# Two-layer cross-attention and expert kernel: expert rows returned inside the second attention, its first key work done in the experts' block, and the last norm split over three engines

## What was changed

Experts 0 no longer reads its rows back: it loads the first two contexts early, and after its last matmul TensorE turns both and projects the keys of batch 0, with three ScalarE copies. The sparse attention issues the read of the expert rows in three pieces (columns 0 to 1, 2 to 3, 4 to 15); VectorE adds the first two and GpSimd the third, VectorE takes the statistics piece by piece, and keys and queries are stored and stacked separately. In the last norm VectorE sums the first pair of columns itself, and for the first three of the four groups ScalarE does the scaling and GpSimd the last addition.

```diff
 # attention(), sparse only
+            first_tiles = (0, QT, 2 * QT, NT)
+            back = c.w1[:, 0:NT * D].rearrange("p (t d) -> p t d", d=D)
 @block.sync
+            def return_rows():
+                for p in range(2):
+                    sp.wait_ge(c.y_out[p], 16 * ((tiles + 1 - p) // 2))
+                for n in range(3):
+                    lo, hi = first_tiles[n:n + 2]
+                    sp.dma_start(back[:, lo:hi, :], c.results[lo * P:hi * P, :].rearrange("(t p) d -> p t d", p=P)
+                                 ).then_inc(s["back"][n], 16)
...
-            for b in range(2):
-                load(b, b)
+            if sparse:
+                return_rows()
...
-            store_parts(0)
-            stack(0, 0, 0)
-            stack(0, 0, 1)
+                store_part(0, 1)                       # keys
+                stack_first(1, slice(0, H), "k_first")
+                store_part(0, 0)                       # queries
+                stack_first(0, slice(0, H // 2), "stack_lo")
+                stack_first(0, slice(H // 2, H), "stack_hi")
+                sp.wait_ge(s["k_first"], SLOTS * 16)
             store_parts(1)
             stack(1, 1, 0)
             max_rows(0, 0)
 @block.gpsimd
-                split(0)
-                split(1)
+                pool.wait_ge(s["back"][2], 16)
+                pool.wait_ge(s["q_parts"], 1)
+                for t in range(2 * QT, NT, QT):
+                    nc.gpsimd.tensor_tensor(c.x[:, t:t + QT, :], c.x[:, t:t + QT, :], back[:, t:t + QT, :], ALU.add).then_inc(s["pairs"], 1)
 @block.scalar
-            act.wait_ge(s["eps"], 1)
-            nc.scalar.activation(rstd[:, :], c.mv[:, :, 1], ACT.Sqrt).then_inc(s["root"], 1)
-            prep_first(0)
-            prep_first(1)
+                high(0, 1, kf, s["kf"], s["k_sent"], s["k_hi"])
+                middle(0, 1, kf, s["k_rest"], s["k_mid"])
                 act.wait_ge(s["cst"], 2)
+                v_out(0, 0)
+                root(0)
+                x_first(0)
+                root(1)
+                k_high(1)
+                q_high(0)
+                middle(1, 1, kf, s["k_rest"], s["k_mid"])
+                middle(0, 0, qf, s["q_rest"], s["q_mid"])
+                x_first(1)
+                q_high(1)
+                middle(1, 0, qf, s["q_rest"], s["q_mid"])
+                root(2)
                 act.wait_ge(s["times"], 2)
-                v_out(0, 0)
 @block.vector
+            def take(n):
+                lo, hi = first_tiles[n:n + 2]
+                if n < 2:
+                    dve.wait_ge(s["back"][n], 16)
+                    nc.vector.tensor_tensor(c.x[:, lo:hi, :], c.x[:, lo:hi, :], back[:, lo:hi, :], ALU.add).then_inc(s["added"], 1)
+                    dve.wait_ge(s["added"], n + 1)
+                for t in range(lo, hi):
+                    if n == 2 and t % QT == 0:
+                        dve.wait_ge(s["pairs"], (t - lo) // QT + 1)
+                    nc.vector.bn_stats(c.stat[:, t, :], c.x[:, t, :]).then_inc(s["stat"], 1)
...
-            inverse_deviations(nc, dve, s, c, rstd[:, :], newton[:, :])
-            norm_tokens(0)
-            norm_tokens(1)
+                k_rest(0); k_low(0)
+                take(0); deviations(0); norm_tokens(0)
+                take(1); deviations(1); norm_tokens(1)
+                k_rest(1); q_rest(0); k_low(1); q_low(0); q_rest(1); q_low(1)
+                take(2); deviations(2)
                 # then, as before: the constants `times`, and maximum(0, n) for the 16 heads
 @block.tensor
-            for b in range(2):
-                turn_x(b)
-                turn_c(b, b)
-                queries(b)
-                keys(b, b)
-            values(0, 0, 2)
+                values(0, 0, 1)
+                pe.wait_ge(s["cT"], 2)
+                pe.wait_ge(s["v"], 2)
+                keys(1, 1)
+                turn_x_first(0)
+                queries(0)
+                turn_x_first(1)
+                queries(1)
 # mixture(), layer 0: end of the block
-                for n in range(NT // GROUP):
-                    load_back(sp, 0, n, GROUP)
-                    # and on VectorE per group of 4 columns: the add to c.x and four bn_stats
+                # TensorE: turn both contexts, project the keys of batch 0; ScalarE: copies to cT[0], cT[1], kf
 # mixture(), layer 1: last norm
 @block.gpsimd
+                for n in range(NT // UNIT - 2):
+                    pair = slice(n * UNIT, (n + 1) * UNIT)
+                    pool.wait_ge(s["scaled"], UNIT * (n + 1))
+                    nc.gpsimd.tensor_tensor(c.x[:, pair, :], xn[:, pair, :], c.x[:, pair, :], ALU.add).then_inc(s["z"], 1)
 @block.scalar
+                    if n == NT // GROUP - 1:
+                        break
+                    act.wait_ge(s["rstd2"], 4 * (n + 1))
+                    act.wait_ge(s["centred"], GROUP * (n + 1))
+                    for t in range(n * GROUP, (n + 1) * GROUP):
+                        nc.scalar.activation(xn[:, t, :], xn[:, t, :], ACT.Copy, scale=rstd2[:, t:t + 1]).then_inc(s["scaled"], 1)
 @block.vector
+                if n < NT // GROUP - 1:
+                    return                             # finish(): the last step is left to the two others
...
+            dve.wait_ge(s["back"][0], 16 * K)
+            nc.vector.tensor_tensor(xn[:, 0:UNIT, :], back[:, 0, 0:UNIT, :], back[:, 1, 0:UNIT, :], ALU.add).then_inc(s["summed"], 1)
```

More of the change, by code:

```diff
@@ L308, in sb @@
             return st.enter_context(nc.sbuf_tensor(f"a{layer}_{name}", shape, dt))
-        ctx_sb = [sb(f"ctx{p}", [P, QT, D], F32) for p in range(2)]
+        ctx_sb = c.ctx_sb if sparse else [sb(f"ctx{p}", [P, QT, D], F32) for p in range(2)]
         rstd, newton = sb("rstd", [P, NT], F32), sb("newton", [P, NT], F32)
         xn = sb("xn", [P, QT, D], F32)
-        xT, cT = sb("xT", [P, KT, S], F32), [sb(f"cT{p}", [P, KT, S], F32) for p in range(2)]
-        qf, kf = sb("qf", [P, KT, S], F32), sb("kf", [P, KT, S], F32)
+        xT, qf = sb("xT", [P, KT, S], F32), sb("qf", [P, KT, S], F32)
+        cT = c.cT if sparse else [sb(f"cT{p}", [P, KT, S], F32) for p in range(2)]
+        kf = c.kf if sparse else sb("kf", [P, KT, S], F32)
         parts = [sb(f"parts{n}", [P, 3, KT, S], BF16) for n in range(2)]
@@ L343, in attention, with stacked @@
         s["ctx"] = [nc.alloc_semaphore(f"a{layer}_ctx{p}") for p in range(2)]
+        if sparse:
+            s.update(c.ahead)
         s["fall"] = [nc.alloc_semaphore(f"a{layer}_fall{p}") for p in range(2)]
+        s["back"] = [nc.alloc_semaphore(f"a{layer}_back{n}") for n in range(3)]
         ps_s, ps_st, ps_o = c.ps[:, 0:2, :], c.ps[:, 2:4, :], c.ps[:, 4:6, :]
         M0, M1 = c.ps[:, 6, :], c.ps[:, 7, :]
-        STACKED = 2 * SLOTS * 16
+        def stacked(b):
+            return 2 * SLOTS * 16 * b - sparse * SLOTS * 16
         number = (2, 2, 1, 0, 2, 0, 2, 2, 3, 2) if sparse else (4, 2, 0, 2, 3, 0, 2, 0, 2, 1)
@@ L404, in store_parts @@
             def store_parts(b):
-                left, ready = counts(STACKED * b, b + 1)
+                left, ready = counts(stacked(b), b + 1)
                 if later(b):
@@ L433, in max_rows, with store_part, stack_first @@
                     sp.dma_start(qs[p][row:row + NC, :, :], mp[0:NC * H, a, :]).then_inc(s["m_rows"], 16)
-            for b in range(2):
-                load(b, b)
+            def return_rows():
+                tiles = expert_tiles(ins, 0)
+                for p in range(2):
[4 more added lines that the diff above has]
+                                 ).then_inc(s["back"][n], 16)
+            def store_part(b, n):
+                sp.wait_ge(s[("q_parts", "k_parts")[n]], b + 1)
+                sp.dma_start(c.parts_dram[n].rearrange("a (t p) q -> p a t q", p=P), parts[n][:, :, :, :]
+                             ).then_inc(s[("q_sent", "k_sent")[n]], 16)
+            def stack_first(n, heads, done):
+                dst, order, stored = ((qs[0], Q_PART, "q_sent"), (ks[0], K_PART, "k_sent"))[n]
+                sp.wait_ge(s[stored], 16)
+                for slot, part in enumerate(order):
+                    sp.dma_start(dst[slot * DK:(slot + 1) * DK, heads, :],
+                                 c.parts_dram[n, part].rearrange("(h d) q -> d h q", d=DK)[:, heads, :]).then_inc(s[done], 16)
+            if sparse:
+                return_rows()
+            else:
+                for b in range(2):
+                    load(b, b)
             sp.wait_ge(s["mark"], 3 if sparse else 2)
@@ L443, in _ @@
                                  ).then_inc(s["kmark"], 16)
-            store_parts(0)
-            stack(0, 0, 0)
-            stack(0, 0, 1)
+            if sparse:
+                store_part(0, 1)
[4 more added lines that the diff above has]
+                sp.wait_ge(s["k_first"], SLOTS * 16)
+            else:
+                store_parts(0)
+                stack(0, 0, 0)
+                stack(0, 0, 1)
             store_parts(1)
```

(161 more changed lines are left out.)

3 lines of the change are left out of this document (2 added, 1 removed).

## The computation

```python
x = x + L0_xattn(layernorm(x), ctx, ctx, mask)   # dense attention, masked keys, biases, softmax
x = x + L0_ffn(layernorm(x))                     # 4 experts of width 1024, gelu, top 1 by argmax of the gate
x = x + L1_xattn(layernorm(x), ctx, ctx)         # blocks of 64 x 64: softmax inside each block pair of a fixed list,
                                                 # the block outputs are summed per query block
x = x + L1_ffn(layernorm(x))                     # 8 experts of width 512, relu, top 2 by softmax of the two logits

def L1_ffn(x, Wg, bg, W1, b1, W2, b2, gamma, beta):
    topk_vals, topk_idx = top_k(x @ Wg + bg, 2)
    w = softmax(topk_vals)
    h = relu(einsum("bsd,edf->bsef", x, W1) + b1)
    eo = einsum("bsef,efd->bsed", h, W2) + b2
    y = sum(take(eo, topk_idx) * w) + x
    return gamma * (y - mean(y)) * rsqrt(var(y) + 1e-5) + beta
```

## Where the time went without the edit

| | |
|---|---|
| median of 3 runs | 1041.41 us (1040.78 to 1047.7) |
| the profiled execution, its own time | 1043.9 us |
| its span in the profile | 1042.1 us |
| TensorE busy | 835.8 us (80%) |
| VectorE busy | 647.5 us (62%) |
| ScalarE busy | 444.5 us (43%) |
| GpSimd busy | 418.4 us (40%) |

### One profiled run, no edit

The page is one execution under the profiler, slowest core; times in us unless marked ns, Lnnn a source line. Parts: engine busy times, 40 slices in busy tenths (PEclk is TensorE's granted clock), DMA queues, the critical chain, the costliest instruction groups (busy, mean ns, idle before and its releaser), DMA issues. The chain is left out here.

```text
span 1042.1 us, 19888 instructions
## 1 busy us (share of the span) xinstructions
PE 835.8 (80%) x6410; PEld 630.2 (60%) x6411; DVE 647.5 (62%) x1339; ACT 444.5 (43%) x727; POOL 418.4 (40%) x407
## 2 busy tenths in 40 slices
PE   1678899999985679999635789999885739999964
PEld 1445565666543679999522556666543729999941
DVE  4466688777744622222154579999986666656648
ACT  4333344544342244444122556666652215555520
POOL 1003666666783022232122255555454015555520
PEclk9788899999998579999957889999997559999987
DMA  6044454345510211111225654455410312222244
GB/s 191 23 132 118 88 143 123 115 117 121 122 47 26 76 36 37 36 40 27 69 58 146 144 125 138 131 130 143 134 44 15 119 21 67 68 73 68 70 131 142
DMA packets 128014, 95.23 MB, mean 91 GB/s; under 512 B 16168, under 2 KB 120907, under 8 KB 127820
## 3 DMA queue, kind: packets, MB, share of 16 engines
q1 hardware_dynamic: 104044, 57.57, 21.7%
q10 hardware_dynamic: 18336, 21.56, 6.4%
q0 software_dynamic: 5568, 15.25, 4.9%
HBM read 67.01 MB, written 26.50 MB: 90 GB/s over the span
## 5 line engine op out<-in xcount | busy, mean ns | idle before, releaser
L644 ACT ACTIVATE a_pt<-ps 128x512 f32<-128x512 f32 x256 | 145.0, 599 | 195.4 <-PE ps L914 178.3
L478 POOL TENSOR_TENSOR a_pt<-a_pt,a_counts 128x512 int32<-128x512 int32 x128 | 163.8, 1305 | 113.8 <-ACT a_pt L644 113.2
L719 DVE TENSOR_REDUCE a_m<-ps 128x2 f32<-128x512 f32 (+1 forms) x256 | 164.7, 680 | 71.7 <-PE ps L891 40.8
L1537 PE MATMUL ps<-f_xsT,f_w 128*128 128x128 f32 x1232 | 150.0, 278 | 0.0
L1537 PEld LDWEIGHTS ps<-f_xsT,f_w 128*128 128x128 f32 x1232 | 145.5, 195 | 0.1
L1567 PE MATMUL ps<-w,f_hT 128*128 x616 | 142.9, 380 | 2.2 <-DVE f_y L1396 1.4
L891 PE MATMUL ps<-a_ks,a_qs 96*128 96x256 bf16 x512 | 113.1, 290 | 34.4 <-DVE a_m L719 18.9
L1191 POOL DMA_INDIRECT results<-f_y,f_target x58 | 58.8, 1014 | 161.7 <-DVE f_y L1398 104.3
L1567 PEld LDWEIGHTS ps<-w,f_hT 128*128 128x128 f32 x616 | 112.6, 190 | 16.0 <-issue 3.0
L1369 DVE TENSOR_TENSOR f_hT<-ps,f_b 128x512 f32<-128x512 f32 (+1 forms) x58 | 50.2, 866 | 110.0 <-PE ps L1537 109.0
L748 DVE RECIPROCAL a_sums<-a_sums 128x128 f32<-128x128 f32 x128 | 112.8, 919 | 5.8 <-ACT a_out L598 5.8
(11 more groups left out here) (234 smaller groups left out, 1222.2 us busy)
## 6 DMA issues: line engine op xcount, KB each, us to landing
w<-in_L_ffn_W ACTq DMA_DIRECT2D x32, 512.0 KB, 4.2
parts<-a_parts SPq DMA_DIRECT2D x32, 384.0 KB, 3.0
a_qs<-parts SPq DMA_DIRECT2D x192, 64.0 KB, 2.9
a_ks<-parts SPq DMA_DIRECT2D x192, 64.0 KB, 2.8
a_ctx<-in_ctx SPq DMA_DIRECT2D x16, 256.0 KB, 3.4
normed<-f_xn SPq DMA_DIRECT2D x8, 512.0 KB, 3.0
x<-in_x ACTq DMA_DIRECT2D x1, 2048.0 KB, 17.6
w<-results SPq DMA_DIRECT2D x4, 512.0 KB, 6.2
```

Of the source, the lines that this page charges most:

```text
L478: nc.gpsimd.tensor_tensor(bits, bits, counts[p][:, :], ALU.mult).then_inc(s["p"], 1)
L644: nc.scalar.activation(pt[:, n % PB, :], ps_st[:, n % 2, :], ACT.Exp).then_inc(s["p" if sparse else "exp"], 1)
L719: nc.vector.tensor_reduce(dst, src, AX.X, ALU.max).then_inc(s["max"], 1)
L1537: op = nc.tensor.matmul(ps_h[p][:, f * P:(f + 1) * P], w1[p][:, k * F + f * P:k * F + (f + 1) * P], xsT[p][:, k, :], start=k == 0, stop=k ...
```

## Forecast, written ahead of the run

A VectorE and DMA chain sets the time at two seams where TensorE idles, VectorE becoming the attention seam's limit. 1041.4 - 10.5 (seam) - 5.0 (scalings) - 1.5 (first pair) = 1024.4, say 1024.5 us; range 1018 to 1033.

## Measured

New time over old: 0.9915, so faster.

| | before | with the change |
|---|---|---|
| median of 8 runs | 1043.8 us (1040.78 to 1047.7) | 1035.95 us (1030.54 to 1037.42) |
| ratio, 95% interval | | 0.9915 [0.9888, 0.9943] |
| the profiled execution, its own time | 1043.9 us | 1037.42 us |
| its span | 1042.1 us | 1035.7 us |

The ratio and its interval are estimated from the single runs, so they are not exactly the quotient of the two medians. The changed kernel is 0.85% faster, 6 to 12 us by the interval, where 17 us were forecast. The forecast of 1024.5 us set out from the median of 1041.4 us known at the time; the median of the 8 runs is 1043.8 us, so 2.4 us of the distance between forecast and measurement lie in the starting point.

The account below looks back on a forecast made before the run.

Parts of the forecast that it names:

- The block boundary: End of experts 0: block ends at an estimated 517.5 us, so attention starts near 518.5 us, 13 us earlier.
- The first scores: Start of sparse attention: first scores expected near 543 us instead of 558.8, as keys go ahead and queries are stacked alone.
- VectorE's bill ahead of the maxima: Sparse attention, batch 0: VectorE owes statistics, aggregates, a root and constants, 8.5 us, freeing it at about 549.5 us.
- The step that failed at the seam: Sparse attention: VectorE's bill starts behind batch 1's split at about 541 us; maxima end near 560.5 instead of 570.7.
- the way to the other side: Seam: 1.5 MB read delays key store, GpSimd slows VectorE, batches start out of step; 1045 us; slower by over 1%: 0.03.
- The first pair's sum: Last norm: summing the first pair on VectorE spares the wait for cold identity matmuls; second pair still waits; 1.5 us.
- The three scalings: Last norm: three of VectorE's four 1.67 us scalings go to ScalarE and GpSimd, 5.0 us; groups still cost some 4.

## Afterwards

### Why the prediction was wrong: 1024.5 us were forecast, 1035.95 us measured

The forecast of faster was right, its size was not: 17 us off 1041.4 were forecast, 10.5 at the seam between experts 0 and the sparse attention and 6.5 in the last norm. The measured ratio is 0.9915 [0.9888, 0.9943], which is 6 to 12 us, and the time lies outside the range of 1018 to 1033 us. A gain above 1% had been given the chance of 0.85, one within 1% that of 0.12. Of the 11.4 us between forecast and measured median, 2.4 lie in the starting point (1041.4 us forecast from, 1043.8 us measured beside it); about 4 are missing at the seam, 3.5 to 5.6 in the norm.

Two stretches of the profiled executions are used below. The seam stretch runs from the start of the last second-layer matmuls of experts 0 to the end of batch 0's maxima in the sparse attention; the tail runs from the start of the last second-layer matmuls of experts 1 to the end of the span. The last norm sums and normalises 16 columns, two to a pair and four to a group.

**The main cause of the measured gain** is the seam. With only the seam part of the change the kernel stands at 0.9911 [0.9881, 0.9941] of before; with only the norm part at 0.9988 [0.9969, 1.0006]. From the last matmuls of experts 0 to the end of batch 0's maxima, four profiled kernels with the new seam (the whole change, the seam part alone, the whole change with 20 and with ten extra matmuls in its last block) took 55.5, 57.2, 56.0 and 55.9 us, two with the old one 62.0 and 62.5: about 6 us. What ends last there is no longer the way of the queries but VectorE: with its statistics of columns 4 to 15, their roots and the constants moved into time in which it waited, nothing left out, the stretch fell to 51.4 us and the kernel to 0.9869 [0.9845, 0.9893] of before.

**The block boundary.** It was forecast that experts 0 would end after two turned contexts and a key projection, so that attention starts 13 us earlier. It held: counted from the start of the last expert matmuls, the first work behind the barrier comes at 9.7 us (517.25 - 507.56) and not at 22.5, by this row of before:

```profile
531.28 0.89 SPq L401 DMA_DIRECT2D a_ctx<-in_ctx  x2
```

**The first scores.** Forecast 543 us, 34.3 us into the stretch; measured 37.7. They are late by 3.4 us, but VectorE, busy with other work, first reads them at 44.3 us.

**VectorE's bill ahead of the maxima.** The forecast named VectorE as the new limit and sized its bill (statistics, aggregates, a root and constants) at 8.5 us. Both held: 543.38 to 551.85 us is 8.5 us, and the maxima took 11.2 us where 11 to 12 were forecast.

**The step that failed at the seam** is the start of that bill, "behind the split of batch 1 at about 541" (the split of queries and keys into three bf16 parts): 32.3 us into the stretch, measured 35.8 (543.38 - 507.56), and 36.2 to 37.6 in three other kernels with this seam. The forecast's own times, 570.7 less 560.5, make 10.2 us, put as 10.5; the 3.5 us are nearly all that separates them from the 6.5 us of this pair of traces. In the trace ScalarE, which must not overwrite key and query parts before their store has landed, idled 3.22 us for the store of batch 0's keys to DRAM and 1.31 us for that of its queries. They took 9 and 5.4 us from issue where the page before shows 3.0 us as the median; the 1.5 MB read of the expert rows had been issued 3.8 us ahead of the key store in the same queue, and six transfers that read the keys back stacked had been issued 4 us ahead of the query store. This delay was named only as the way to the other side, with its own time; it happened in small. How much of it order alone can repair was tried: with the key store issued ahead of the large read the key wait was gone, the query store took 6.5 us instead of 5.4, and the stretch took 54.2 us, 1.3 us less than with the whole change. So the read accounts for about 3 of the key store's 9 us; that the other traffic of the queue makes up the rest of both delays is likely, but not shown.

The DMA page of the Trainium skill (DMA: Bandwidth & Descriptors, section Queues, rings and completion order) says that on each DMA engine the descriptors of a queue are consumed in ring order. By that, a small store behind a large read waits for it, and the trace agrees (9 us behind the read, 6 us ahead of it).

**The first pair's sum.** It was forecast that summing the first pair of columns on VectorE saves 1.5 us. This step failed: it saved nothing. The statistics of the second pair start 15.15 us into the tail before and 15.11 us after. Before the change TensorE began its sums 10.0 us into the tail, with the first pair's rows; it took 3.5 us for that pair, at a granted clock of 0.50 in all but its end, and 1.65 us more for the second, at 1.00. Now it begins at 11.3 us, with the second pair's rows, and it is this pair that takes 3.8 us at 0.50. The slow sum was not spared but moved on to the next pair. With ten extra matmuls in TensorE's idle time the clock stayed at 1.00, and these statistics started 13.36 us into the tail: the low clock costs 1.75 us here.

**The three scalings.** It was forecast that their 5.0 us leave the chain. VectorE's end moved by 2.1 us (37.1 us into the tail before, 35.0 after). From one group's first centring to the next the times were 5.63 us each before and 5.53, 4.28 and 4.45 us after, where the forecast had some 4. The first of these steps has two delays. TensorE's late sum splits the statistics, 0.5 us. And the addition of eps, which then falls at the start of one of GpSimd's additions, takes 1.17 us instead of 0.41. In four kernels with the same norm in which the clock stayed at 1.00 or was back there sooner, this step took 4.30 us: two with extra matmuls (ten and 20), and two without any. In the other two steps only VectorE's small instructions grew, as told below; and VectorE's end is not the program's: 4.5 us follow it instead of 3.5. In all, the tail took 38.1 to 39.7 us in four kernels with the new norm and no extra matmuls, 40.6 and 41.1 us in two with the old one: 0.9 to 3.0 us came of the 6.5.

**What stays open.** In all six profiled executions with the new norm SyncE waits 1.3 to 1.6 us for TensorE's queue at the end of the block, in the two with the old norm 0.2 us. This is as much as the 1.1 us behind VectorE's end; why TensorE's queue arrives later was not tried. Nor is it shown why the clock came back at about 14.5 us of the tail in some kernels with the new norm and at about 17 us in others. And the attention loop between the two seams, which the change does not touch, took from 206.0 to 212.7 us in eight profiled executions with no order to it. So a single pair of total times cannot show an effect of 3 us here. A stretch shows it better, but it too varied by 1.7 us at the seam and by 1.6 us in the tail under the same code, and each kernel has one profiled execution.

### What to carry to other kernels

Work taken off one side of a barrier is paid again where the pipeline starts: ask which engine ends last there, and put what it owes into the waits it already has ahead of that point; here the stretch took 51.4 us and not 55.5 to 57.2, at least 4 us on top of the 6 that the move itself gave. Before a large read is queued, look at which small stores will follow it in the same queue and who waits for their landing. When an engine's share of a chain is handed to others, check the producer that feeds the chain first: here TensorE had stood idle for 9 us and delivered its first sum at a granted clock of 0.50, in 3.8 us, and the pair of columns taken off it saved nothing.

### What the runs showed of the hardware that was not expected

The size of the clock's effect on a short tail: an identity sum of a 128x512 fp32 pair takes four instructions, about 0.85 us each at the granted clock of 0.50 and 0.43 us at 1.00, 3.4 against 1.7 us a pair. Ten matmuls in idle time, 8.85 us of TensorE that nothing else wanted, brought the tail to 36.7 us, from 38.1 to 39.7 us in the four kernels with the same norm without them.

Small VectorE instructions can wait for a whole GpSimd instruction. The addition of eps to four columns takes 0.17 us in the kernel before and with the seam part alone. With GpSimd adding pairs beside it, it took 1.17 us and ended at 1018.20 us, when GpSimd's second addition, begun at about 1016.93 us (1015.68 plus half of 2.50), ended at 1018.18 us. In the two later groups it took 0.41 and 0.40 us, as it started late in GpSimd's first addition: 1022.08 to 1022.49 us, with GpSimd's ending at 1022.46 us (1021.19 plus 1.27). With the norm part alone the first of the three took 1.23 us. The product of the Newton step, with two operands in SBUF, went from 0.15 to 0.32 us (1023.38 to 1023.70 us, GpSimd's ending at 1023.68), while the four aggregates kept their 0.38 us beside the same GpSimd addition as the eps of 0.41 us. So a stretched instruction costs what is left of GpSimd's when it starts. The SBUF page of the Trainium skill (SBUF — State Buffer, section SBUF: two separate sides) describes an exclusive lock on a port pair that VectorE and GpSimd share, for VectorE instructions that use both of its ports or have two SBUF inputs; it is held for the whole instruction, with the other engine blocked. By that, the stretched instruction ends with GpSimd's, and the trace agrees.
